# Two-head attention steps, maxima in halves and a shared pool of PSUM banks, in a four-block transformer

### Which function is being tuned?

```python
def attend(q, k, v):                      # (B, 16, 256, 8)
    s = einsum('bhqd,bhkd->bhqk', q, k) * 8 ** -0.5
    return einsum('bhqk,bhkd->bhqd', softmax(s), v)

# block 0 and 1: modulated norm, self-attention, cross-attention to context, gelu MLP of 512
x = x + gate_a * (attend(*split(modulate(ln(x)) @ W_qkv + b)) @ W_proj + b)
x = x + (attend(ln(x) @ W_qc + b, *split(ln(context) @ W_kvc + b)) @ W_cproj + b)   # block 1: context without ln
x = x + gate_m * (gelu(modulate(ln(x)) @ W1 + b) @ W2 + b)
# block 2: cross-attention alone, both sides modulated
x = x + (attend(ada_ln(x) @ Wq + b, *split(ada_ln(context) @ Wkv + b)) @ Wp + b)
# block 3: self-attention in windows of 64 rolled by 32; cross-attention over the
# 16 largest scores of each row; MLP silu(a) * b; each with its gate
x = x + gate * (window_attend(...) @ w_so + b)
x = x + gate * (topk_attend(...) @ w_co + b)
x = x + gate * ((silu(u) * v) @ w_m2 + b)
```

### What does the change do?

Score and top-k steps take two heads of one plane, on two neighbouring row groups, and write to two banks; VectorE reduces both at once. A window step takes two planes and two row groups, and there are four of them instead of eight. Maxima of full and window layers go out in two halves of eight heads instead of one of sixteen. Weights steps keep two heads, but the loop over row groups is innermost. `mix` sums two planes into one bank, so that there are two copies instead of four, and `divide` has four transposes instead of eight. PSUM is one pool of eight banks, from which each step takes one or two; one score or top-k step and two mixes may hold banks at a time. ScalarE writes the high parts of q and k once each instead of twice, and GpSimd copies them to their second place. The scheduler has new durations, a model of the clock, new offsets of rank by kind and by batch and layer, and the leads of the batches are 141, 94, 31, 23 instead of 120, 80, 40, 0.

```diff
@@ the scheduler: steps, offsets, durations, banks
+def steps_of(l):
+    return 4 if ATTN[l]["kind"] == "window" else 8
+
+def heads_of(l, n):
+    if ATTN[l]["kind"] == "window":
+        return (n // 2 * 2, n // 2 * 2 + 1), (n % 2 * 2, n % 2 * 2 + 1)
+    return (n // 2,), (n % 2 * 2, n % 2 * 2 + 1)
+
+def last_step(l, s):
+    return s // 2 * 2 + 1 if ATTN[l]["kind"] == "window" else 2 * s + 1
...
+SLOTS = {"qk": 2, "pt": 3, "left": 2, "nm": 2, "zc": 2}
+SCORES_HOLD, MIX_HOLD = 1, 2
...
     def rank(t):
-        return tail[t] + lead[t[1][1]]
+        kind, b, l, _ = t[1]
+        return tail[t] + lead[b] + FIRST.get(kind, 0.0) + EARLY[b][CHAIN.index(l) if l in CHAIN else 0]
...
+    def banks_for(step, now):
+        kind, b, l, u = step
+        if kind in ("scores", "topk") and holding("scores", "topk") == SCORES_HOLD:
+            return None
+        if kind == "mix" and u % 2 == 0 and holding("mix") == MIX_HOLD:
+            return None
...
-LEAD = (120.0, 80.0, 40.0, 0.0)
+LEAD = (141.0, 94.0, 31.0, 23.0)
@@ PSUM
-        wide = es.enter_context(nc.psum_tensor("wide", [P, 2, 4, N], F32))
-        score = es.enter_context(nc.psum_tensor("score", [P, 2, 512], F32))
-        misc2 = es.enter_context(nc.psum_tensor("misc", [P, 2, 512], F32))
+        banks = es.enter_context(nc.psum_tensor("banks", [P, 8, 512], F32))
@@ GpSimd, qk
                     for c, t in ((1, 1), (0, 2)):
+                        nc.gpsimd.tensor_copy(parts[:, slot, 3 - t, c, :].bitcast(F32),
+                                              parts[:, slot, 0, c, :].bitcast(F32))
                         lo = parts[:, slot, t, c, :]
@@ ScalarE, qk
-                    for c, twice, lo, scale, bias in ((1, slice(0, 3, 2), 1, 1.0, k_bias),
-                                                      (0, slice(0, 2), 2, SCALE, q_bias)):
-                        ps = misc[:, N * c:N * c + N]
-                        nc.scalar.activation(parts[:, slot, twice, c, :],
-                                             ps.rearrange("p (o n) -> p o n", o=1).broadcast_to([P, 2, N]),
-                                             ACT.Identity, scale=scale, bias=bias)
+                    for c, lo, scale, bias in ((1, 1, 1.0, k_bias), (0, 2, SCALE, q_bias)):
+                        ps = bank_of(step)[:, N * c:N * c + N]
+                        nc.scalar.activation(parts[:, slot, 0, c, :], ps, ACT.Identity, scale=scale, bias=bias)
@@ VectorE, scores and topk
-                        nc.vector.tensor_reduce(rows[:, u // 4, u % 4, :], ps.rearrange("p (t k) -> p t k", t=NT), AX_X,
+                        first += planes[0] % 2
+                        nc.vector.tensor_reduce(mx[:, b, :, first:first + 3:2].rearrange("p t g -> p g t"),
+                                                pair_of(step).rearrange("p g (t k) -> p g t k", t=NT), AX_X,
                                                 ALU.max).then_inc(fin, 1)
...
-                    for t in range(NT):
-                        ins = nc.vector.max(top8[:, b, r, g, t, :], ps[:, N * t:N * t + N])
+                    for i in range(4):
+                        ins = nc.vector.max(best[:, i, :], ps[:, i, :])
                     link(ins)
@@ TensorE, scores and topk
-                    for i, s in enumerate(planes_of_scores(l, u)):
+                    planes, groups = heads_of(l, u)
+                    for i, s in enumerate(planes):
                         pe.wait_ge(stacked[b][s], 16 * (l + 1))
                         for t in range(NT):
-                            ins = nc.tensor.matmul(ps[:, at:at + (P if window else N)],
-                                                   QKS[b][32 * g:32 * g + 32, s, 0, P * t:P * t + P],
-                                                   QKS[b][32 * g:32 * g + 32, s, 1, keys], start=True, stop=True)
+                            for g in groups:
...
+                                ins = nc.tensor.matmul(to, QKS[b][32 * g:32 * g + 32, s, 0, P * t:P * t + P],
+                                                       QKS[b][32 * g:32 * g + 32, s, 1, keys], start=True, stop=True)
@@ TensorE, maxima
-                            ins = nc.tensor.transpose(misc[0:NH, P * t:P * t + P], mx[:, b, NH * t:NH * t + NH],
+                            ins = nc.tensor.transpose(bank[0:8, P * t:P * t + P], mx[:, b, t, 8 * u:8 * u + 8],
                                                       ident[:])
@@ TensorE, mix and divide
-                    for g in range(4):
-                        h = 4 * u + g
-                        for t in range(NT):
+                    for t in range(NT):
+                        for g in range(4):
+                            first = 18 * (4 * u + g) - 9 * (u % 2)
...
+                            ins = nc.tensor.matmul(bank[32 * g:32 * g + 32, to], V[:, b, t, first:first + 32], weights,
+                                                   start=(t == 0 and u % 2 == 0), stop=(t == NT - 1 and u % 2 == 1),
                                                    tile_position=(0, 32 * g))
...
                     for t in range(NT):
-                        for s in range(4):
-                            n = (4 * t + s) * P
-                            ins = nc.tensor.transpose(ps[:, n:n + P], mixT[:, b, s, P * t:P * t + P], ident[:])
+                        for s in range(2):
+                            n = (2 * t + s) * P
+                            ins = nc.tensor.transpose(bank[:, n:n + P], mixT[:, b, s, P * t:P * t + P], ident[:])
```

More of the change, by code:

```diff
@@ L141 @@
     ("pe", "pbias"): 0.5, ("dve", "pbias"): 0.45,
[L142 to L148, removed]
@@ new lines @@
+    ("pe", "values"): 0.45, ("act", "values"): 0.42,
+    ("pe", "scores"): 0.45, ("dve", "scores"): 1.2,
+    ("pe", "maxima"): 0.2, ("act", "maxima"): 0.35, ("sp", "maxima"): 0.65,
+    ("pe", "weights"): 0.45, ("act", "weights"): 0.95,
+    ("pe", "topk"): 0.45, ("dve", "topk"): 6.1, ("pool", "topk"): 1.25,
+    ("pe", "mix"): 0.9, ("act", "mix"): 0.33, ("pe", "divide"): 0.5, ("dve", "divide"): 1.0,
+    ("pe", "heads_out"): 0.25, ("act", "heads_out"): 0.35, ("pe", "residual"): 0.45, ("dve", "residual"): 0.42,
@@ L164 @@
-READER = {"mods": "dve", "gates": "dve", "pbias": "dve", "context": "act", "normed": "act", "qk": "act",
-          "values": "act", "mix": "act", "heads_out": "act", "residual": "dve", "down": "dve", "maxima": "act",
-          "weights": "act", "divide": "dve", "up": "act", "up_gate": "dve", "scores": "dve", "topk": "dve"}
+    ("pe", "up"): 1.75, ("act", "up"): 1.5, ("pe", "up_gate"): 1.75, ("dve", "up_gate"): 1.75,
+    ("pe", "down"): 1.8, ("dve", "down"): 0.42, ("sp", "store"): 0.7,
+}
+WINDOW, COLD_BELOW, WARM_ABOVE = 3.413, 0.36, 0.75
@@ new lines @@
+AREA = {"scores": 0.4, "topk": 0.4, "weights": 0.4}
+FIRST = {"divide": 86, "down": -5, "gated": 18, "heads_out": 34, "maxima": -14, "mix": -60, "pre": -22,
+         "qk": 1, "residual": -11, "scores": -19, "stack": 4, "stats": 31, "topk": -49, "up": 6,
+         "up_gate": -38, "values": -22, "weights": -39, "z": 59}
+EARLY = [[-23, 13, -73, 16, 45, -31, -10, 13, 0, 113],
[3 rows of a table added]
+LANDS = 2.0
+STACK_LANDS = 4.0
+LATE = 0.25
+HOP = 0.12
+SLOTS = {"qk": 2, "pt": 3, "left": 2, "nm": 2, "zc": 2}
+BANKS = {k: 1 for k in ("mods", "gates", "pbias", "context", "normed", "qk", "values", "mix", "heads_out",
+                        "residual", "down", "maxima", "divide")}
@@ new lines, with reader_of @@
+BANKS.update({k: 2 for k in ("scores", "topk", "weights", "up", "up_gate")})
+READER = {"mods": "dve", "gates": "dve", "pbias": "dve", "context": "act", "normed": "act", "qk": "act",
+          "values": "act", "mix": "act", "heads_out": "act", "residual": "dve", "down": "dve",
+          "maxima": "act", "weights": "act", "divide": "dve", "up": "act", "up_gate": "dve", "scores": "dve",
+          "topk": "dve"}
+SCORES_HOLD, MIX_HOLD = 1, 2
+def reader_of(step):
+    kind, b, l, u = step
+    return READER[kind], ((kind, b, l, u // 2) if kind == "mix" else step)
@@ L232, in plan @@
             topk = lay["kind"] == "topk"
[L233 to L251, removed]
@@ L252, in plan @@
-            prev = mixed = None
[L253 to L259, removed]
@@ new lines, in plan @@
+            prev = mixed = None
+            for n in range(steps_of(l)):
+                t = task("pe", ("weights", b, l, n), maxed[heads_of(l, n)[0][-1]],
+                         prev and ("pe", ("weights", b, l, n - 1)), picked.get(n))
+                prev = task("act", ("weights", b, l, n), t, prev)
+                for s in heads_of(l, n)[0]:
+                    if n == last_step(l, s):
+                        mixed = task("pe", ("mix", b, l, s), prev, values, mixed)
+                        if s % 2:
+                            task("act", ("mix", b, l, s // 2), mixed)
@@ L268, in busy @@
         if kind == "weights" and ATTN[l]["kind"] == "topk" and eng == "pe":
-            d = 0.9
```

(48 more changed lines are left out.)

432 lines of the change are left out of this document (239 added, 193 removed), and 3 rows, old and new, of the table EARLY.

### What did one profiled run look like?

The page is one execution under the profiler, slowest core; times in us unless marked ns, Lnnn a source line. Parts: engine busy times, 40 slices in busy tenths (PEclk is TensorE's granted clock), DMA queues, the critical chain, the costliest instruction groups (busy, mean ns, idle before and its releaser), DMA issues.

```text
span 830.0 us, 14443 instructions
## 1 busy us (share of the span) xinstructions
PE 694.1 (84%) x5066; PEld 470.7 (57%) x5066; DVE 519.2 (63%) x1455; ACT 405.8 (49%) x677; POOL 240.4 (29%) x471
## 2 busy tenths in 40 slices
PE   4899997899899898989899887997688968866755
PEld 3675554566566565666566655665555645544533
DVE  3366466635456564646551567778876889899931
ACT  3234555476827476755656570574044713533321
POOL 7511113232333124242112330235010721521302
PEclk9557577798969698969786985597556975886866
DMA  9620203111312401040402060006000220020000
GB/s 346 191 51 3 52 6 65 35 32 23 69 37 52 103 2 43 15 101 8 97 2 53 2 153 1 3 2 145 8 3 1 53 57 3 1 59 0 2 7 6
DMA packets 21700, 39.22 MB, mean 47 GB/s; under 512 B 2496, under 2 KB 6656, under 8 KB 21248
## 3 DMA queue, kind: packets, MB, share of 16 engines
q1 hardware_dynamic: 20912, 37.82, 18.5%
q10 hardware_dynamic: 720, 0.49, 0.2%
HBM read 7.96 MB, written 0.52 MB: 10 GB/s over the span
## 4 chain that ended last, share of the span: by engine, by line
PE 56%; DVE 21%; POOL 7%; DMA 5%; issue 5%; ACT 4%; SPq 2%; POOLq 0%; ACTq 0%; DVEq 0%
PE score L979 14%; PE misc L1025 13%; PE wide L1002 8%; DVE maxima L860 4%; PE wide L1061 4%; DVE left L874 3%; DVE left L882 3%; DVE top L879 3%; PE wide L1036 3%; DVE top L871 3%; DMA qk_stack<-centred 2%; DMA qk_stack<-qk_parts 2%; PE misc L1072 2%; ACT softmax_T L757 2%; SPq L584 2%
## 5 line engine op out<-in xcount | busy, mean ns | idle before, releaser
L860 DVE TENSOR_REDUCE maxima<-score 128x2 f32<-128x512 f32 x320 | 211.8, 687 | 149.0 <-PE score L979 148.0
L757 ACT ACTIVATE softmax_T<-wide 128x1024 f32<-128x1024 f32 (+1 forms) x224 | 211.2, 968 | 106.3 <-PE wide L1002 54.1
L979 PE MATMUL score<-qk_stack 32*128 32x256 f32 (+1 forms) x896 | 215.4, 387 | 53.1 <-DVE maxima L860 20.9
L979 PEld LDWEIGHTS score<-qk_stack 32*128 32x128 f32 x896 | 145.4, 241 | 125.2 <-DVE maxima L860 45.4
L1025 PE MATMUL misc<-softmax_T,values 128*32 128x256 f32 (+1 forms) x1792 | 145.4, 450 | 9.8 <-issue 5.8
L1002 PE MATMUL wide<-qk_stack 32*128 32x256 f32 (+1 forms) x896 | 130.6, 389 | 17.4 <-DMA qk_stack<-centred 9.1
L1002 PEld LDWEIGHTS wide<-qk_stack 32*128 32x128 f32 x896 | 88.3, 240 | 63.4 <-issue 36.3
L686 POOL TENSOR_SCALAR unpicked<-left 128x512 bf16<-128x512 f32 x64 | 39.5, 617 | 191.0 <-DVE left L882 155.1
L1025 PEld LDWEIGHTS misc<-softmax_T,values 128*32 128x32 f32 x1792 | 62.0, 128 | 50.4 <-issue 28.7
L768 ACT ACTIVATE mixed_T<-misc 128x256 f32<-128x256 f32 x112 | 43.6, 389 | 62.0 <-PE misc L1025 61.6
L764 ACT ACTIVATE centred<-misc 16x256 f32<-16x256 f32 (+1 forms) x40 | 14.8, 370 | 104.0 <-PE misc L990 77.8
(11 more groups left out here) (95 smaller groups left out, 802.7 us busy)
## 6 DMA issues: line engine op xcount, KB each, us to landing
qk_stack<-qk_parts SPq DMA_DIRECT2D x112, 256.0 KB, 4.7
weights<-in_w SPq DMA_DIRECT2D x1, 2368.0 KB, 18.3
weights<-in_w SPq DMA_DIRECT2D x1, 1408.0 KB, 13.1
row_biases<-in_rows SPq DMA_DIRECT2D x1, 1088.0 KB, 10.3
weights<-in_w SPq DMA_DIRECT2D x1, 832.0 KB, 8.7
x<-in_x SPq DMA_DIRECT2D x1, 512.0 KB, 4.7
context<-in_ctx SPq DMA_DIRECT2D x1, 512.0 KB, 7.1
out<-x SPq DMA_DIRECT2D x4, 128.0 KB, 2.1
```

The lines of the kernel that those rows point to most:

```text
L757: nc.scalar.activation(pT[:, slot, u % 2, :, 0:cols], wide[:, SLOT["wide", step], :, 0:cols], ACT.Exp).then_inc(fin, 1)
L860: nc.vector.tensor_reduce(rows[:, u // 4, u % 4, :], ps.rearrange("p (t k) -> p t k", t=NT), AX_X, ALU.max).then_inc(fin, 1)
L979: ins = nc.tensor.matmul(ps[:, at:at + (P if window else N)], QKS[b][32 * g:32 * g + 32, s, 0, P * t:P * t + P], QKS[b][32 * g:32 * g + 32 ...
```

### How fast was the old version?

| what | before |
|---|---|
| median of 3 runs | 837.08 us |
| profiled execution: span | 830.0 us |
| PE busy | 694.1 us (84%), 5066 matmuls |
| DVE busy | 519.2 us (63%), 1455 instructions |
| ACT busy | 405.8 us (49%), 677 instructions |
| POOL busy | 240.4 us (29%), 471 instructions |
| chain that ended last, by engine | PE 56%, DVE 21%, POOL 7%, DMA 5%, issue 5%, ACT 4% |

### Did it help?

Faster: a run takes 16.7% less time than it did.

The changed kernel takes 691.32 us (median of 4, 690.01 to 698.8) against 833.47 us (median of 4 in the same comparison): the ratio is 0.833, 95% interval 0.826 to 0.840. The profiled execution spans 688.2 us, against 830.0 us before. Some executions of most kernels here fall into a slower state: medians are over all executions, ratios over the fast ones, so the two can differ by one or two per cent.

A forecast was written before the change was run, and what follows sets the result against it. The prediction took TensorE (40 to 400 us) and then VectorE (560 to 700 us) to bound the kernel. It summed 837 - 60 (TensorE) - 10 (top-k chain) - 3 + 3 (GpSimd) to about 767 us, range 728 to 808.

The forecast's parts named there:

- Two-head score steps take 70 to 80 us off TensorE's busy time: TensorE: two-head score steps bring scores (215.4 us) near the price of weights (130.6 us), minus 70 to 80 us.
- that is some 80 us less ... net about minus 60: TensorE's sum: scores and transposes less, half maxima about 10 more, some 80 us less; after 20 given back, about minus 60.
- Only one score step may now hold banks, so VectorE waits for each: Score banks between TensorE and VectorE: a single score step holds banks, so VectorE waits; one reason for giving back 20 us.
- 20 us that the prediction gave back: TensorE: 20 us of its saving returned, for a possibly lower clock with fewer, more overlapped matmuls and for VectorE's waits.
- The order is planned anew, for which no row gives a price: Scheduler: new order of all steps, unpriced; the slower side, about 870 us through waits and a sinking clock, had chance 0.06.
- Halves of maxima let weights start earlier: Maxima to weights steps: maxima in halves let weights start earlier; no size given for this gain.
- Half of the divide transposes go, minus 17 us: TensorE: half of the divide transposes (33.5 us) go, minus 17 us.
- half of the mix copies too, but ScalarE isn't the bound: ScalarE: loses half its mix copies and half of each double write; at 209 of 360 us not the bound, no gain.
- Top-k takes 10 us off the chain: VectorE's chain: waits between top-k instructions halve, about 0.4 us per pair of heads, 32 pairs, minus 10 us.
- the larger reductions little: VectorE: reducing two heads at once pays the fixed part of 687 ns maxima once, minus 15 us, mostly hidden.
- GpSimd's copies cost 3 us at the end: GpSimd: two more copies per query-key step, some 1 us, mostly hidden by three other batches, plus 3 us at the end.
- The 3 us that the sum takes off beside them: The minus 3 in the sum 837 - 60 - 10 - 3 + 3, which the prediction doesn't assign to a named part.

### Why the direction was right and the size was wrong

The prediction said 767 us, a gain of 70; the kernel takes 691.3 us, a gain of 142. The main cause of the gain is two changes that pay in full only together: two-head score steps take work from TensorE, and the shared pool of PSUM banks keeps that from turning into waits. In the old kernel two-head steps alone gave nothing (831.8 us, ratio 1.008), the pool alone some 21 us (802.7), and with both it took 784.0 us; and in the new steps, ordered by the scheduler's old rules, putting the old split of PSUM back raises the time from 737.9 to 821.7 us (82 us of the profiled span, of which TensorE is idle for 65). In the end TensorE is busy 132 us less (562.2 instead of 694.1) and idle 10 us less. About a third of the gain, 47 us, is the new order of the steps. The prediction had no gain for the pool, for the third softmax slot or for the order.

- **Two-head score steps take 70 to 80 us off TensorE's busy time.** Right for the score matmuls, and even small: with two-head steps alone in the old kernel they fell from 215.4 to 129.8 us. A timeline shows why: at full clock a one-head step of two matmuls and a two-head step of four both take 0.50 us. But the step from there to the time, "that is some 80 us less ... net about minus 60", failed: with this part alone the kernel took 831.8 us. TensorE's busy time fell by only 40 us, since score matmuls had partly run beside others and the other groups took 17 us longer, and its idle time rose from 136 to 174 us: VectorE, with one pair of banks to read from, waited 178 us for scores instead of 149, and TensorE waited 38 us instead of 17 before the weights products, which need the row maxima. Busy time taken from an engine that is 91% full, as TensorE was from 40 to 400 us, is time gained only if the next matmul is ready and has a bank.
- **Only one score step may now hold banks, so VectorE waits for each.** This part of the 20 us that the prediction gave back had the wrong sign, and was the prediction's largest miss in reading the code. The hold limits steps whose reader the scheduler has not yet booked; once the reduction is booked, the next score step may take another pair and run while VectorE still reads the first. VectorE's idle time before the reductions of full layers was 149 us in the old kernel, 101 with the pool alone, 91 with pool and two heads, and 72 in the changed kernel (127 in the new steps with the old rules of order, so the order has a part in it). A truly single score pair is what the sentence describes, and it was measured: with fixed pairs of banks (one for scores, two for weights and MLP) the new steps took 830.6 us instead of 737.9, with a second pair for scores 774.6. The pool alone in the old kernel gave 2.5% (802.7 us, ratio 0.975), some 21 us, all of it in TensorE's busy time (657.9 us instead of 694.1, idle 137 instead of 136), since more one-head steps ran beside each other.
- **The third softmax slot was not priced.** It stands in the diff as `"pt": 3`: with two slots the new steps took 776.2 us instead of 737.9. With a third slot the next weights products and exponentials need not wait for a mix to read the last: ScalarE's idle time before the exponentials was 104 us with three and 153 with two. What a third slot would give the old kernel wasn't tried.
- **The order is planned anew, for which no row gives a price.** A term left at zero. With the old rules of order the new steps took 737.9 us, with the new order 691.3: about 47 us. A search for another order on the old steps gave 824.5 us (0.995 of the kernel before), no gain; whether another order could help the old steps stays open, and so does whether the order pays only with the new steps and banks.
- **20 us are given back, since the clock may be lower too.** It was so for two-head steps alone, where the granted clock over the span was 0.732 instead of 0.751 and the mixes, the same work, took 153.8 us instead of 145.4. For the whole change it had the wrong sign: the clock rose to 0.819, and the MLP's first matmuls, whose shape and count stayed, took 38.5 us instead of 45.1. Of the levels 1.2 and 2.4 GHz, TensorE ran more of its time at the upper one. In four kernels with the same steps and matmuls the clock rose as idle time fell: busy 638.7 us with fixed pairs (clock 0.724, idle 190), 611.9 with two softmax slots (0.740, idle 164), 594.5 with the pool and three slots (0.769, idle 137) and 562.2 in the changed kernel (0.819, idle 126). But the sum of idle time doesn't set the clock. The old steps in another order had 108 us of it at 0.729, where the old kernel had 136 at 0.751; the new steps with both halves of the maxima late had 160 us at 0.773 and were busy 585.5, less than with 137 us. What else sets it, no run here takes apart. The Trainium skill says in "TensorE: Matmul & The Clock Gate", section "HAM oscillation — how this bites in real kernels", that a wait for data that is long enough puts the array back to the slow clock; the four kernels agree in direction, the other two show that the sum of waits is not the measure.
- **Halves of maxima let weights start earlier.** Not resolved: with both halves planned late the new steps took 747.3 instead of 737.9 us, with intervals that overlap.
- **Half of the divide transposes go, minus 17 us; half of the mix copies too, but ScalarE isn't the bound.** Doing the transposes and the mix copies twice in the changed kernel gave 710.3 us, 13 to 19 us more (intervals just touch), with 14 us more work for TensorE and 19 for ScalarE. The forecast had 17 us less work for the transposes and nothing for the copies; how the time divides between them wasn't tried.
- **Top-k takes 10 us off the chain, the larger reductions little.** A step is 6.20 us for two heads where two of one head took 6.6: 0.4 us on 32 steps, 13 us, near the forecast; what it gave in time was not tried by itself. The larger reductions took 21 us from VectorE's busy time (211.8 to 190.4); with one per head again the changed kernel took 695.8 us, an interval that overlaps its own.
- **GpSimd's copies cost 3 us at the end.** They take 397 ns each. With ScalarE's double write back the kernel took 696.5 us; no cost is to be seen. The 3 us that the sum takes off beside them stand on no row.

The steps add up as follows, each from a run: two heads in the old kernel, nothing; with the pool, 784.0 us; with merged mixes and divides, the third slot, halves, the other order within weights steps, GpSimd's copies, one pass of context statistics instead of two, and the scheduler's new durations, 737.9; with the new order, 691.3. Each share holds for this sequence only, since the parts need one another: the split of banks, late halves and two slots together took the new steps to 848.4 us, 2.9% over the old kernel.

### What carries over to other kernels?

Where an engine is 90% busy, its work is not all of the price, and a group's busy time is not all the engine's, since groups overlap: look at who frees the buffer that its next instruction writes, and price a change of rings, slots or banks by the idle time before the groups on both sides of it. A first stage that gets twice as fast needs a second output buffer, or its gain turns into waits: a second pair of banks for scores brought 830.6 us down to 774.6. A limit in a scheduler's code should be read as what it limits in the booked order, not as what it forbids on the chip. And TensorE's clock should be read from the profile of each version: the same matmuls were busy 562 to 639 us here, and neither the amount of work nor the sum of the gaps told it ahead.

### What did the runs show that was not expected?

- Four matmuls of 32 rows on two row groups take the 0.50 us of two matmuls on one. Two one-head steps that follow one another at once do so too, and with a pool of banks alone the one-head score matmuls were busy 179.7 us instead of 215.4. The order of issue within the four doesn't matter (218.8 us of busy time for scores and weights when alternating, 220.1 when not). The Trainium skill says in "TensorEngine Tiling (Array Packing)", section "Key Properties", that tiles can load weights and multiply in parallel; the trace agrees, with four matmuls on two row groups in the 0.50 us of two on one.
- The same 5002 matmuls kept TensorE busy between 562.2 and 638.7 us, depending only on order and buffers, with the granted clock between 0.819 and 0.724. Less idle time went with a higher clock in some pairs of kernels and with a lower one in others.
- Reductions that follow one another overlap at their ends: 320 of 682 ns (218 us added up) took 200.1 us of busy time, 160 of 1219 ns (195 us) took 190.4. Against two reductions that stand back to back, one instruction for two heads saves 10 us of busy time over the kernel, not the 23 us that the means suggest; against the old kernel, whose reductions stood further apart, it is 21 us (211.8 to 190.4).
